# Moving the logarithm series of the scan's time step from GpSimd to VectorE

## The edit

The 22 GpSimd instructions of `time_steps` are gone. VectorE does the series itself, in thirteen instructions behind the three of the ratio, at the same place of the list. It multiplies and adds in one instruction (`scalar_tensor_tensor`), and the factor -1 goes into the product with `NEGA`. GpSimd has no step at `ratio` any more, and the semaphore between the two is gone. All instructions here work on 128x256 elements.

```diff
-            def time_steps(b):
-
-
-                pool.wait_ge(ratio_ready, b + 1)
-                link(nc.gpsimd.tensor_tensor(DTQ, DTR, DTR, ALU.mult))
-                link(nc.gpsimd.tensor_scalar(DTP, DTQ, 1.0 / 17.0, 1.0 / 15.0, ALU.mult, ALU.add))
-                for k in range(6, -1, -1):
-                    link(nc.gpsimd.tensor_tensor(DTP, DTP, DTQ, ALU.mult))
-                    link(nc.gpsimd.tensor_scalar(DTP, DTP, 1.0 / (2 * k + 1), None, ALU.add))
-                link(nc.gpsimd.tensor_tensor(DTP, DTP, DTR, ALU.mult))
-                link(nc.gpsimd.tensor_scalar(DTP, DTP, 2.0, None, ALU.mult))
-                link(nc.gpsimd.tensor_scalar(DTV, DTV, 0.0, None, ALU.max))
-                link(nc.gpsimd.tensor_tensor(DTV, DTV, DTP, ALU.add))
-                v3 = DTV.rearrange("p (t h) -> p t h", t=T)
-                link(nc.gpsimd.tensor_tensor(DTA.rearrange("p (t h) -> p t h", t=T), v3,
-                                             NEGA[:, :].unsqueeze(1).to_broadcast([P, T, NH]), ALU.mult))
-                nc.gpsimd.tensor_scalar(DTA, DTA, -1.0, None, ALU.mult).then_inc(da_ready, 1)
-
             def weighted(b, t, lv):
 
                 if (t, lv) == (0, 0):
@@ -750,8 +731,6 @@
                     aw = AW[n % 2].rearrange("p (g j) -> p g j", j=32)
                     nc.gpsimd.tensor_tensor(aw, EXPOP[n % 2].unsqueeze(1).to_broadcast([P, QUADS * 4, 32]),
                                             SLOT.unsqueeze(2).to_broadcast([P, QUADS * 4, 32]), ALU.mult).then_inc(aw_ready, 1)
-                elif kind == "ratio":
-                    time_steps(*at)
                 elif kind == "lev":
                     weighted(*at)
                 elif kind == "st":
@@ -1233,6 +1212,22 @@
                 copied(dve, "dt", b)
                 nc.vector.tensor_scalar(DTA.bitcast(i32), DTV.bitcast(i32), 0x7FFFFFFF, None, ALU.bitwise_and).then_inc(dtabs_ready, 1)
 
+            def log_steps():
+
+                link(nc.vector.tensor_scalar(DTQ, DTU, 2.0, None, ALU.add))
+                link(nc.vector.reciprocal(DTP, DTQ))
+                link(nc.vector.tensor_tensor(DTR, DTU, DTP, ALU.mult))
+                link(nc.vector.tensor_tensor(DTQ, DTR, DTR, ALU.mult))
+                nc.vector.tensor_scalar(DTV, DTV, 0.0, None, ALU.max)
+                link(nc.vector.tensor_scalar(DTP, DTQ, 1.0 / 17.0, None, ALU.mult))
+                for k in range(7, 0, -1):
+                    link(nc.vector.scalar_tensor_tensor(DTP, DTP, 1.0 / (2 * k + 1), DTQ, ALU.add, ALU.mult))
+                link(nc.vector.scalar_tensor_tensor(DTP, DTP, 1.0, DTR, ALU.add, ALU.mult))
+                link(nc.vector.scalar_tensor_tensor(DTV, DTP, 2.0, DTV, ALU.mult, ALU.add))
+                nc.vector.scalar_tensor_tensor(DTA.rearrange("p (t h) -> p t h", t=T), DTV.rearrange("p (t h) -> p t h", t=T),
+                                               -1.0, NEGA[:, :].unsqueeze(1).to_broadcast([P, T, NH]),
+                                               ALU.mult, ALU.mult).then_inc(da_ready, 1)
+
             def mask_products(b):
 
                 src = full(dve, "G", b)
@@ -1331,9 +1326,7 @@
                 elif kind == "ratio":
 
                     dve.wait_ge(dtexp_ready, at[0] + 1)
-                    link(nc.vector.tensor_scalar(DTQ, DTU, 2.0, None, ALU.add))
-                    link(nc.vector.reciprocal(DTP, DTQ))
-                    nc.vector.tensor_tensor(DTR, DTU, DTP, ALU.mult).then_inc(ratio_ready, 1)
+                    log_steps()
                 elif kind == "G":
                     mask_products(*at)
                 elif kind == "xt":
```

More of the change, by code:

```diff
@@ L521, in program @@
         dtexp_ready = sem("dtexp_ready")
-        ratio_ready = sem("ratio_ready")
         da_ready = sem("da_ready")
```

## The computation

```python
zxbcdt = u @ in_proj_w.T
z, xBC, dt_raw = jnp.split(zxbcdt, [D_INNER, D_INNER + CONV_DIM], axis=-1)
conv = jax.lax.conv_general_dilated(xt, conv_w[:, None, :], (1,), [(D_CONV - 1, 0)], ...)
xBC = silu(jnp.transpose(conv + conv_b[None, :, None], (0, 2, 1)))
x, B, C = jnp.split(xBC, [D_INNER, D_INNER + D_STATE], axis=-1)
dt = jax.nn.softplus(dt_raw + dt_bias)       # [512 tokens, 64 heads]
A = -jnp.exp(A_log)
y = _chunked_scan(xh, dt, A, B, C)           # uses dt * A and x * dt
```

## Where the time went without the edit

| | before |
|---|---|
| median of 3 runs | 714.35 us |
| the profiled execution's own time | 718.03 us |
| its span on the core | 716.2 us |
| PE busy (TensorE) | 602.5 us, 84% |
| DVE busy (VectorE) | 441.7 us, 62% |
| ACT busy (ScalarE) | 213.2 us, 30% |
| POOL busy (GpSimd) | 201.2 us, 28% |
| chain that ended last | PE 48%, DVE 31%, issue 10%, ACT 7%, POOL 1% |
| mean granted TensorE clock | 0.907 of full speed |

### Its profile

How to read it: one execution, slowest core, us unless ns; L and a number is a source line. 1 busy time by engine, 2 the same in 40 slices (tenths; PEclk the granted TensorE clock), 3 DMA queues, 4 the chain that set the end, 5 groups by cost and what they waited for, 6 DMA issues and landing times.

```text
span 716.2 us, 7004 instructions
## 1 busy us (share of the span) xinstructions
PE 602.5 (84%) x2504; PEld 380.9 (53%) x2504; DVE 441.7 (62%) x754; ACT 213.2 (30%) x359; POOL 201.2 (28%) x190
## 2 busy tenths in 40 slices
PE   1968989998898969999999879779596797868996
PEld 1423366543455535777778355346463654337775
DVE  6899954984782333453523856996665489992220
ACT  0411103646546556123431542000243411101120
POOL 0000003411143104138110267552107285421000
PEclk9989979869898669999999999899798899888999
DMA  8401000000000000002000000000000000000001
GB/s 321 169 0 67 0 1 0 16 1 15 1 16 16 1 0 1 1 1 77 1 0 1 0 1 0 0 1 0 1 0 1 0 0 2 0 0 1 1 0 59
DMA packets 7074, 13.86 MB, mean 19 GB/s; under 512 B 2000, under 2 KB 5120, under 8 KB 6272
## 3 DMA queue, kind: packets, MB, share of 16 engines
q1 hardware_dynamic: 4448, 7.83, 3.3%
q10 hardware_dynamic: 2592, 5.59, 2.1%
HBM read 11.32 MB, written 1.05 MB: 17 GB/s over the span
## 4 chain that ended last, share of the span: by engine, by line
PE 48%; DVE 31%; issue 10%; ACT 7%; DMA 2%; POOL 1%; SPq 1%; DVEq 0%; ACTq 0%; POOLq 0%
PE bank L1528 16%; PE bank L1439 14%; DVE U L1273 7%; PE bank L1395 3%; PE bank L1453 3%; DVE U L1023 2%; DVE U L1265 2%; DVE U L1030 2%; DVE U L1323 2%; PE bank L1635 2%; PE bank L1384 1%; DVE U L1257 1%; DVE U L1018 1%; PE bank L1604 1%; DMA X<-in_x 1%
## 5 line engine op out<-in xcount | busy, mean ns | idle before, releaser
L720 POOL TENSOR_TENSOR U<-HT,U 128x512 f32<-128x512 f32 x62 | 77.8, 1279 | 71.8 <-PE bank L1646 41.4
L1646 PE MATMUL bank<-U 128*128 128x512 f32 x112 | 62.7, 689 | 20.7 <-DVE U L1265 19.7
L726 POOL TENSOR_TENSOR RSTD<-VEPS,NHALF 128x4 f32<-128x4 f32 x12 | 12.2, 1017 | 217.3 <-DVE VEPS L1052 217.3
L1439 PE MATMUL bank<-XTH,WUGH 128*128 128x512 f32 x128 | 58.7, 459 | 3.4 <-DVE XTL L1072 3.4
L1213 DVE SCALAR_TENSOR_TENSOR HT<-bank,WSUG,SG 128x512 f32<-128x512 f32 x32 | 23.9, 750 | 58.4 <-PE bank L1439 30.9
L1528 PE MATMUL bank<-WDN,HT 128*128 128x256 f32 x256 | 56.1, 380 | 1.6 <-DVE HT L1213 1.1
L1273 DVE TENSOR_TENSOR U<-U 128x512 f32<-128x512 f32 x62 | 54.0, 872 | 0.3
L1439 PE MATMUL bank<-XT,WGHOST 128*128 128x512 f32 (+1 forms) x96 | 44.4, 612 | 10.8 <-DVE WGHOST L1035 9.4
L1528 PE MATMUL bank<-WGHOST,HT 128*128 128x256 f32 (+1 forms) x192 | 50.0, 416 | 4.1 <-DVE HT L1209 2.1
L1528 PEld LDWEIGHTS bank<-WDN,HT 128*128 128x128 f32 x256 | 48.5, 190 | 9.3 <-issue 2.8
L1439 PE MATMUL bank<-XTL,WUGH 128*128 128x512 f32 x128 | 51.4, 401 | 0.0
(11 more groups left out here) (187 smaller groups left out, 1136.5 us busy)
## 6 DMA issues: line engine op xcount, KB each, us to landing
U<-in_w_ug ACTq DMA_DIRECT2D x2, 1024.0 KB, 11.5
U<-in_w_in SPq DMA_DIRECT2D x1, 1344.0 KB, 5.7
CST<-in_cst ACTq DMA_DIRECT2D x1, 1176.5 KB, 12.5
U<-in_gu_idx SPq DMA_DIRECT2D x1, 1120.0 KB, 13.5
X<-in_x SPq DMA_DIRECT2D x2, 512.0 KB, 13.2
WDN<-in_w_dn ACTq DMA_DIRECT2D x2, 512.0 KB, 14.1
U<-in_w_qkv SPq DMA_DIRECT2D x1, 1024.0 KB, 4.7
U<-HT SPq DMA_DIRECT2D x16, 64.0 KB, 2.0
```

Source lines behind the costliest of these rows:

```text
L720: nc.gpsimd.tensor_tensor(W[n % 3].rearrange("p (h c) -> p h c", c=HP), xd, ft.unsqueeze(2).to_broadcast([P, NH, HP]), ALU.mult).then_inc( ...
L1439: ins = nc.tensor.matmul(dst[0:rows, :], w, xt, start=(t == 0), stop=(t == len(terms) - 1))
L1646: done(nc.tensor.matmul(dst[:, :], GM[:, col:col + P], W[n % 3], start=True, stop=True), "lev", b, t, lv)
```

## Forecast, written ahead of the run

The prediction took VectorE to set the pace where the change acts, with TensorE waiting for it. Two batches at 5.9 us (11.8 us) plus TensorE's lower clock made 12.5 us: 714.35 + 12.5 = 726.9 us, range 723.0 to 730.5 us.

## Timing with the edit

The kernel now needs 2.4% more time.

The kernel after the change takes 729.54 us, the median of 4 runs (723.39 to 733.69), beside 714.95 us before; the ratio is 1.0237, 95% interval 1.0159 to 1.0314. The ratios leave out runs of the kernel before that count as disturbed; they stand a little above what the medians of all runs give, 14.6 us or 2.0%.

The account below looks back on a forecast made before the run.

Parts of the forecast that it names:

- TensorE waits for VectorE here, and GpSimd has slack: At the scan's start, VectorE sets the pace; TensorE idled 2.05 and 3.54 us before the second z projection; GpSimd had slack.
- 5.9 us of VectorE time a batch: Thirteen instructions ahead of convolutions four to six: 5.6 us, 5.9 us with gaps, fused ones at 0.46 us; 11.8 us for two batches.
- its wait of 0.78 us: VectorE's wait for GpSimd before batch 0's first product with the time step: disappears, but is off the chain and gives nothing.
- 0.5 to 1 us for TensorE's clock in batch 0, nothing in batch 1: In batch 0, a TensorE stop of about 8 us should bring the lower clock: about 0.5 us, perhaps 1.
- 12.5 us in all: Whole kernel: estimated slowdown of 12.5 us, from 714.35 to 726.9 us; slower was given 0.95.
- A range from 723.0 to 730.5 us: Whole kernel's time after the change, forecast between 723.0 and 730.5 us around 726.9 us.
- The way to no slowdown, the added time vanishing in VectorE's idle 4.93 us: Before the next unit, idle time absorbs the added 5.9 us: about 715.5 us; held unlikely, within 0.3% given 0.03.

## Review

### Why the prediction was right in its mechanism and too low in its time

The main cause of the slowdown: the thirteen series instructions stand on VectorE ahead of the last three convolutions, and TensorE can't go on with the z projections (four in each batch's scan, the last three of them twelve matmuls of 128x512) until VectorE has taken the fourth convolution out of its PSUM bank. The series took 5.57 us a batch, and TensorE's stop grew from 2.05 to 7.62 us in batch 0 and from 3.54 to 9.12 us in batch 1. With the series still on VectorE but behind the sixth convolution, the stops were 2.17 and 3.66 us and the kernel took 716.98 us, beside 714.09 for the kernel before and 728.65 with the change.

- **TensorE waits for VectorE here, and GpSimd has slack.** This was right. Thirteen instructions of the same kind added in that place, with GpSimd's series left alone, made the kernel as slow as the change did and 2 us more (730.64 us). A second thirteen added 15.0 us to the time from the scan's start on, as much as they added to TensorE's two stops (7.51 and 7.52 us). Taking 22 instructions from GpSimd gave nothing that any stage shows: its wait of 0.78 us in VectorE's rows is gone, as forecast, and the stage that follows took 97.6 us as before.
- **5.9 us of VectorE time a batch.** This was 0.3 us too high: 5.57 us were measured. A fused instruction from SBUF took 0.42 us, the plain product's time, and not the 0.46 us put between that and the 0.50 us of one that reads PSUM. The last one also overlapped with the convolution behind it.
- **0.5 to 1 us for TensorE's clock in batch 0, nothing in batch 1.** This term of the sum failed: it was too small and left out batch 1. The twelve z matmuls behind the stop went from about 6.4 to 7.16 us (7.45 when timed again) in batch 0, and also from 6.87 to 7.50 us (7.52) in batch 1, 1.4 to 1.7 us together. Before the change no z matmul of batch 0 ran at the lower clock, and batch 1's ran at it for 3.0 us; with the change the granted clock stayed at half for 3.5 us (4.1) and 4.2 us (4.3) after TensorE had gone on. In batch 0 part of this is hidden, as the 6.4 us held short waits for VectorE that are gone. The stage's granted clock, from the time step's projection to the `G` reduction, fell from 1.00 to 0.90 and from 0.91 to 0.85 of 2.4 GHz. The Trainium skill, page "TensorE: Matmul & The Clock Gate", section "What's actually happening", says that the array's clock is gated between 1.2 and 2.4 GHz by how busy the engine has been; the traces agree, with single z matmuls at 0.59 us and others at up to 1.22 us in the kernel before.
- **12.5 us in all.** Both executions of the changed kernel that were traced give more, 13.0 and 13.6 us from the scan's start on. In each batch 5.6 us are VectorE's and 0.6 to 1.0 us the z matmuls'; the rest, 0.5 to 0.8 us, lies between the z matmuls and the `G` reduction of batch 1 and in the stages that the change leaves alone. The two errors, VectorE's term too high and the clock's too low, nearly cancel, which was luck.
- **A range from 723.0 to 730.5 us.** This was the other step that failed. The forecast put everything outside the two scan starts at nothing and left less than 4 us to either side of the sum. Times 714.35 us, the ratio's middle of 1.0237 is 731.3 us, 16.9 us above before, and the runs of the changed kernel alone spread from 723.4 to 733.7 us. The three runs of the kernel before that were known then lay 2 us apart; 17 later ones lay 14 us apart. The traces place most of this spread ahead of the scan, in code that the change leaves alone: 385.4 us at a granted clock of 0.93 in one execution, 394.6 us at 0.91 in another, with VectorE busy for 233.4 us in both. Between the traced 13.0 to 13.6 us and the 14.6 us between the medians, 1.0 to 1.6 us remain that no stage explains, and more than 3 us up to the ratio's 16.9 us; whether this is more than scatter stays open.
- **The way to no slowdown, the added time vanishing in VectorE's idle 4.93 us.** It did not come true where the change put the series: the idle time, which stands behind the sixth convolution and ahead of the feed-forward unit, grew to 5.66 us, since it was itself a wait for TensorE. It came true once the same instructions stood behind the sixth convolution.

### What to carry to other kernels

An engine's idle time takes in added work only if that work stands inside the idle time in the engine's own order. Ask what the instructions behind the new work release, here a PSUM bank on which TensorE waits, and put it behind the last of those. Fewer and faster instructions are no gain when they leave an engine whose result nobody awaits. And where equal code takes 385 us in one execution and 395 in another, compare stages that begin at a common instruction, and give the whole time a range that holds this spread.

### What the runs showed of the hardware

- **VectorE is slowed by GpSimd on some instructions only.** Fused instructions with both tensors in SBUF, 128x256, took 0.42 us with GpSimd idle and up to 0.84 us while GpSimd ran its series from SBUF; thirteen in a row 5.6 against 7.5 us. The convolution's steps, with one tensor in PSUM and one in SBUF, took 6.76 us for nine beside a busy GpSimd and beside an idle one. The Trainium skill, page "SBUF — State Buffer", section "Who interferes with whom", says that a VectorE instruction with two SBUF inputs contends with a GpSimd instruction that reads SBUF, and that one with at most one SBUF input, outside the two-port modes, does not. By that rule, the traces agree on both.
- **A single-source VectorE step was hit too.** The scratch clamp (128x256, one SBUF tensor) took 0.58 us next to GpSimd and 0.29 us without. The same section lists this kind of instruction among those that can enter a two-port mode and then contend; whether it had entered one, no trace here shows.
- **The lower clock's cost is not in proportion to the stop.** The twelve z matmuls took 6.9 us behind a stop of 3.5 us, 7.2 to 7.5 us behind 7.6 to 9.1 us, 8.2 us behind 9.6 and 11.1 us, 7.8 and 8.1 us behind 13.2 and 14.7 us, but 7.5 and 7.9 us behind 17.1 and 18.6 us. In the kernel with the series behind the sixth convolution they took 8.46 us behind a stop of only 3.66 us. What their time does follow is how long the granted clock stayed at half after they had begun: 3.0 us for the 6.9 us, 3.5 to 4.3 us for 7.2 to 7.5 us, 4.3 and 5.0 us for 7.5 and 7.9 us, 4.8 and 5.5 us for 7.8 and 8.1 us, 5.6 and 5.7 us for 8.2 us, and 6.2 us for 8.46 us. So each microsecond at half clock cost about half a microsecond. Behind two stops as alike as 3.54 and 3.66 us the clock stayed low for 3.0 and for 6.2 us, and a single trace does not tell what such a stop will cost.
